# Differential self attention: heads in pairs, outputs in fours, and high parts of weights on ScalarE

### Which function is being tuned?

```python
q, v = _split_heads(x @ Wq.T), _split_heads(x @ Wv.T)
k1, k2 = _split_heads(x @ Wk1.T), _split_heads(x @ Wk2.T)
s1 = jnp.einsum('bhqd,bhkd->bhqk', q, k1) * SCALE
s2 = jnp.einsum('bhqd,bhkd->bhqk', q, k2) * SCALE
s1 = jnp.where(causal[None, None], s1, MIN_VAL)
s2 = jnp.where(causal[None, None], s2, MIN_VAL)
attn = jax.nn.softmax(s1, axis=-1) - lam * jax.nn.softmax(s2, axis=-1)
denom = jnp.maximum(jnp.sum(jnp.abs(attn), axis=-1, keepdims=True), 1e-06)
out = jnp.einsum('bhqk,bhkd->bhqd', attn / denom, v)
```

### What does the change do?

Heads go in pairs. A pair's eight score products alternate between two row tiles of 32 rows; the scores of the first query tile of both heads share a PSUM bank and get one mask product and one maximum. Two pairs are in flight in PSUM. The outputs of four heads are made together, by turns in two column tiles, from eight transposed copies. VectorE takes a pair at a time. ScalarE makes the high parts of w1 and of the shared weights, three chunks of them ahead of the layer norm's copy, and the first six high parts of w2 ahead of the heads; GpSimd keeps the low parts, three chunks of them ahead of its part of the layer norm. Buffers move to make room.

```diff
+        A_BANKS = ((S[0][:, 0], S[0][:, 1], S[1][:, 0]), (S[1][:, 1], ACC[:, 0], ACC[:, 1]))
+        def a_scores(h, t):
+            banks, e = A_BANKS[h // 2 % 2], h % 2
+            return banks[e] if t else banks[2][:, e * 2 * P:(e + 1) * 2 * P]
...
+            def split_low(src, hi, lo, k, before):
+                hi, lo = (w.rearrange("p c n -> p (c n)") for w in (hi, lo))
+                cols = slice(k * 1024, k * 1024 + 1024)
+                pool.wait_ge(w1_hi, before + k + 1)
+                nc.gpsimd.tensor_tensor(lo[:, cols], src[:, cols], hi[:, cols].bitcast(F32), op=ALU.subtract).then_inc(w1_split, 1)
+            for k in range(EARLY_SPLITS):
+                split_low(w1_sb, w1h, w1l, k, 0)
             inverse_deviation(1)
-            pool.wait_ge(scores_ready, TILES)
-            pool.wait_ge(w1_in, 16)
             pool.wait_ge(xn_ready, 2 * TT)
-            def split_weights(src, hi, lo, chunks, before):
-                hi, lo = (w.rearrange("p c n -> p (c n)") for w in (hi, lo))
-                for k in range(chunks):
-                    cols = slice(k * 1024, k * 1024 + 1024)
-                    nc.gpsimd.tensor_copy(hi[:, cols], src[:, cols]).then_inc(w1_hi, 1)
-                    pool.wait_ge(w1_hi, before + k + 1)
-                    nc.gpsimd.tensor_tensor(lo[:, cols], src[:, cols], hi[:, cols].bitcast(F32), op=ALU.subtract).then_inc(w1_split, 1)
-            split_weights(w1_sb, w1h, w1l, W1_CHUNKS, 0)
-            pool.wait_ge(aq_psum, 2)
-            pool.wait_ge(sw_in, 32)
+            for k in range(EARLY_SPLITS, W1_CHUNKS):
+                split_low(w1_sb, w1h, w1l, k, 0)
             pool.wait_ge(w1_split, W1_CHUNKS)
-            split_weights(sw1_sb.rearrange("p c n -> p (c n)"), sw1h, sw1l, SW1_CHUNKS, W1_CHUNKS)
+            for k in range(SW1_CHUNKS):
+                split_low(sw1_sb.rearrange("p c n -> p (c n)"), sw1h, sw1l, k, W1_CHUNKS)
...
+            def split_high(src, hi, k):
+                hi = hi.rearrange("p c n -> p (c n)")
+                cols = slice(k * 1024, k * 1024 + 1024)
+                copy(hi[:, cols], src[:, cols]).then_inc(w1_hi, 1)
+            act.wait_ge(w1_in, 16)
+            for k in range(EARLY_SPLITS):
+                split_high(w1_sb, w1h, k)
             norm_copy(1)
+            for k in range(EARLY_SPLITS, W1_CHUNKS):
+                split_high(w1_sb, w1h, k)
             act.wait_ge(aq_psum, 1)
             copy(aqh[:], S[0].rearrange("p u q -> p (u q)"), ASCALE).then_inc(aq_ready, 1)
             act.wait_ge(small_in, 16 * SMALL)
             for b, src in enumerate((S[1], ACC)):
                 act.wait_ge(aq_psum, b + 2)
                 nc.scalar.activation(aks[:, b, :], src.rearrange("p u q -> p (u q)"), ACT.Identity, scale=signs[:, 0:1]).then_inc(aq_ready, 1)
-            for h in range(AH + 2):
-                if h < AH:
-                    if h >= AR:
-                        act.wait_ge(a_ready, 2 * (h - AR + 1))
-                    for t, ex in ((0, ex0), (1, ex1)):
-                        n = P * (t + 1)
-                        act.wait_ge(amax_ready, 2 * h + t + 1)
-                        for br in range(2):
-                            nc.scalar.activation(ex[:, h % AR, br, :], a_bank(h, t)[:, br * n:br * n + n], ACT.Exp,
-                                                 bias=negmax[:, h, t, br:br + 1], accum_out=esum[:, t, br, h:h + 1]).then_inc(aexp_ready, 1)
-                if h == 2:
-                    act.wait_ge(w2_in, 16)
-                if 2 <= h < 2 + WR:
-                    w2_high(h - 2)
-                if h >= 2:
-                    i = h - 2
-                    act.wait_ge(aT_psum, i + 1)
-                    if i >= 2:
-                        act.wait_ge(ao_psum, i - 1)
-                    copy(aT[:, i % 2, :], MX[:, 0, 0:3 * P]).then_inc(aT_ready, 1)
+                if b == 0:
+                    act.wait_ge(sw_in, 32)
+                    for k in range(SW1_CHUNKS):
+                        split_high(sw1_sb.rearrange("p c n -> p (c n)"), sw1h, k)
+            act.wait_ge(w2_in, 16)
+            for p in range(WR):
+                w2_high(p)
+            def a_exps(h, t):
+                ex = (ex0, ex1)[t][:, h // 2 % 2, h % 2]
+                n = P * (t + 1)
+                for br in range(2):
+                    nc.scalar.activation(ex[:, br, :], a_scores(h, t)[:, br * n:br * n + n], ACT.Exp,
+                                         bias=negmax[:, h, t, br:br + 1], accum_out=esum[:, t, br, h:h + 1]).then_inc(aexp_ready, 1)
+            def aT_copy(i):
+                act.wait_ge(aT_psum, i + 1)
+                if i >= 8:
+                    act.wait_ge(ao_psum, i // 4 - 1)
+                copy(aT[i % 8][:], MX[:, 0, 0:3 * P]).then_inc(aT_ready, 1)
+            for k in range(AH // 2 + 2):
+                if k >= 2:
+                    aT_copy(2 * k - 4)
+                if k < AH // 2:
+                    if k >= 2:
+                        act.wait_ge(a_ready, 4 * (k - 1))
+                    act.wait_ge(amax_ready, 3 * k + 1)
+                    a_exps(2 * k + 1, 1)
+                if k >= 2:
+                    aT_copy(2 * k - 3)
+                if k < AH // 2:
+                    act.wait_ge(amax_ready, 3 * k + 2)
+                    a_exps(2 * k, 1)
+                    act.wait_ge(amax_ready, 3 * k + 3)
+                    a_exps(2 * k, 0)
+                    a_exps(2 * k + 1, 0)
...
+            def maxima(k):
+                for n, h in enumerate((2 * k + 1, 2 * k)):
+                    dve.wait_ge(as_psum, 3 * k + n + 1)
+                    nc.vector.tensor_reduce(negmax[:, h, 1, :], a_scores(h, 1).rearrange("p (b k) -> p b k", b=2), AX.X, ALU.max, negate=True).then_inc(amax_ready, 1)
+                dve.wait_ge(as_psum, 3 * k + 3)
+                nc.vector.tensor_reduce(negmax[:, 2 * k:2 * k + 2, 0, :], A_BANKS[k % 2][2].rearrange("p (h b k) -> p h b k", h=2, b=2), AX.X, ALU.max, negate=True).then_inc(amax_ready, 1)
+            def difference(i):
+                heads = slice(2 * i, 2 * i + 2)
+                dve.wait_ge(aexp_ready, 8 * (i + 1))
+                step(nc.vector.reciprocal(rec2[:, :, heads], esum[:, :, 1, heads]))
+                for h in (2 * i, 2 * i + 1):
+                    mark(nc.vector.scalar_tensor_tensor(ratio[:, :, h], rec2[:, :, h], neglam[:, h:h + 1], esum[:, :, 0, h], ALU.mult, ALU.mult))
+                if i >= 2:
+                    dve.wait_ge(aT_psum, 2 * (i - 1))
+                dve.wait_ge(vstep, steps[0])
+                for h in (2 * i, 2 * i + 1):
                     for t, ex, a in ((0, ex0, at0), (1, ex1, at1)):
-                        nc.vector.scalar_tensor_tensor(a[:, i % AR, :], ex[:, i % AR, 1, :], ratio[:, t, i:i + 1], ex[:, i % AR, 0, :], ALU.mult, ALU.add).then_inc(a_ready, 1)
-                    for t, a in ((0, at0), (1, at1)):
-                        dve.wait_ge(a_ready, 2 * i + t + 1)
-                        mark(nc.vector.tensor_reduce(absum[:, t, i:i + 1], a[:, i % AR, :], AX.X, ALU.add, apply_absolute_value=True))
+                        nc.vector.scalar_tensor_tensor(a[:, i % 2, h % 2, :], ex[:, i % 2, h % 2, 1, :], ratio[:, t, h:h + 1], ex[:, i % 2, h % 2, 0, :], ALU.mult, ALU.add).then_inc(a_ready, 1)
+                dve.wait_ge(a_ready, 4 * (i + 1))
+                for t, a in ((0, at0), (1, at1)):
+                    mark(nc.vector.tensor_reduce(absum[:, t, heads], a[:, i % 2], AX.X, ALU.add, apply_absolute_value=True))
+            for k in range(AH // 2 + 1):
+                if k < AH // 2:
+                    maxima(k)
+                if k:
+                    difference(k - 1)
...
-            for h in range(AH + 3):
-                if h < AH:
-                    if h >= AR:
-                        pe.wait_ge(aexp_ready, 4 * (h - AR + 1))
-                    n, r = divmod(h, SLOTS)
-                    slot = slice(32 * r, 32 * r + 32)
+            def a_dots(k):
+                n, r = divmod(2 * k, SLOTS)
+                if k >= 2:
+                    pe.wait_ge(aexp_ready, 8 * (k - 1))
+                for e, t, part, start in ((0, 0, aqh, True), (1, 1, aqh, True), (0, 0, aql, False), (0, 1, aqh, True), (1, 1, aql, False), (1, 0, aqh, False), (0, 1, aql, False), (1, 0, aql, False)):
+                    slot = slice(32 * (r + e), 32 * (r + e) + 32)
+                    w = P * (t + 1)
+                    if (e, t) == (1, 0) and part is aqh:
+                        pe.wait_ge(as_shared, k + 1)
+                    last = mm(a_scores(2 * k + e, t)[:, 0:2 * w], part[slot, n * TOK + t * P:n * TOK + t * P + P], aks[slot, :, n * TOK:n * TOK + w], start=start, stop=False)
+                    if (e, t) == (0, 0) and part is aql:
+                        last.then_inc(as_shared, 1)
+            def a_masks(k):
+                for h in (2 * k + 1, 2 * k):
```

(91 more changed lines are left out.)

### What does the profiler show before the change?

The page is one execution under the profiler, slowest core; times in us unless marked ns, Lnnn a source line. Parts: engine busy times, 40 slices in busy tenths (PEclk is TensorE's granted clock), DMA queues, the critical chain, the costliest instruction groups (busy, mean ns, idle before and its releaser), DMA issues.

```text
span 585.5 us, 6942 instructions
## 1 busy us (share of the span) xinstructions
PE 541.7 (93%) x2496; PEld 338.8 (58%) x2496; DVE 353.1 (60%) x543; ACT 280.7 (48%) x486; POOL 336.9 (58%) x227
## 2 busy tenths in 40 slices
PE   4999999999989999999999999994939999699997
PEld 3777774545545554545445456543715554489997
DVE  3488865667657777557777153334396656425886
ACT  2868643524577453776635455440235644123552
POOL 2433618775878988689987876563992000301441
PEclk9999999999999999999999999996855555769999
DMA  6222020000000000000022600009100000000000
GB/s 197 73 72 73 1 81 8 0 2 0 0 1 2 0 0 2 0 1 1 2 80 81 270 1 0 2 7 361 64 0 0 1 1 0 1 0 1 2 1 19
DMA packets 11642, 20.59 MB, mean 35 GB/s; under 512 B 1110, under 2 KB 7896, under 8 KB 11224
## 3 DMA queue, kind: packets, MB, share of 16 engines
q1 hardware_dynamic: 11608, 20.15, 9.8%
HBM read 19.88 MB, written 0.26 MB: 34 GB/s over the span
## 4 chain that ended last, share of the span: by engine, by line
PE 84%; DVE 9%; ACT 3%; DMA 1%; issue 1%; POOL 0%; SPq 0%; ACTq 0%; DVEq 0%
PE ACC L1073 18%; PE S L1062 10%; PE S L1063 10%; PE S L1217 5%; PE ACC L1259 5%; PE MX L966 5%; PE MX L981 4%; PE S L1004 4%; DVE mpart L723 3%; PE S L1016 3%; PE MX L1186 3%; PE S L1166 2%; PE S L1150 2%; PE MX L1177 2%; PE S L935 2%; DMA wq_sb<-wq_dram 1%
## 5 line engine op out<-in xcount | busy, mean ns | idle before, releaser
L407 POOL TENSOR_TENSOR sum_p<-sum_p,probs 128x512 f32<-128x512 f32 (+1 forms) x124 | 220.2, 1776 | 55.6 <-ACT probs L565 40.0
L565 ACT ACTIVATE probs<-S 128x1024 f32<-128x1024 f32 x128 | 126.2, 1026 | 131.0 <-PE S L1063 128.7
L723 DVE TENSOR_REDUCE mpart<-MX 128x2 f32<-128x1024 f32 x112 | 136.9, 1223 | 74.6 <-PE MX L966 45.2
L1073 PE MATMUL ACC<-probs,V 128*64 128x512 f32 x512 | 123.5, 604 | 0.0
L1062 PE MATMUL S<-Q,K 128*128 128x512 f32 x256 | 104.0, 406 | 3.0 <-ACT Q L474 2.5
L1063 PE MATMUL S<-Q,K 65*128 65x512 f32 x256 | 101.4, 396 | 0.0
L768 DVE TENSOR_TENSOR ACC<-ACC,probs 128x512 f32<-128x512 f32 x65 | 45.2, 696 | 37.1 <-ACT probs L565 37.0
L1062 PEld LDWEIGHTS S<-Q,K 128*128 128x128 f32 x256 | 48.4, 189 | 27.1 <-issue 5.7
L1073 PEld LDWEIGHTS ACC<-probs,V 128*64 128x64 f32 x512 | 31.2, 136 | 54.0 <-issue 41.8
L468 POOL TENSOR_TENSOR w2hl<-w_sb,w2hl 128x256 fp32r<-128x256 f32 x32 | 23.7, 742 | 62.1 <-ACT w2hl L474 62.1
L1063 PEld LDWEIGHTS S<-Q,K 65*128 65x128 f32 x256 | 48.6, 190 | 9.0
(11 more groups left out here) (208 smaller groups left out, 957.3 us busy)
## 6 DMA issues: line engine op xcount, KB each, us to landing
w_sb<-w_dram SPq DMA_DIRECT2D x2, 4096.0 KB, 13.2
raw<-ctxT_dram SPq DMA_DIRECT2D x8, 512.0 KB, 3.2
sw_sb<-sw_dram SPq DMA_DIRECT2D x2, 1024.0 KB, 13.4
wq_sb<-wq_dram SPq DMA_DIRECT2D x1, 1024.0 KB, 7.5
wo_sb<-wo_dram SPq DMA_DIRECT2D x1, 1024.0 KB, 5.0
awk_sb<-awk_dram SPq DMA_DIRECT2D x2, 512.0 KB, 5.0
awq_sb<-awq_dram SPq DMA_DIRECT2D x1, 512.0 KB, 3.7
xs<-x_dram SPq DMA_DIRECT2D x1, 256.0 KB, 2.7
```

What stands on the lines that cost most here:

```text
L407: nc.gpsimd.tensor_tensor(total[:, cols], total[:, cols], probs[:, T % RING, cols], op=ALU.add).then_inc(psum_added, 1)
L565: nc.scalar.activation(probs[:, T % RING], S[T % 2].rearrange("p u q -> p (u q)"), ACT.Exp, scale=XSCALE).then_inc(probs_ready, 1)
L723: nc.vector.tensor_reduce(mpart[:, c, 2 * u:2 * u + 2], src[:], AX.X, ALU.max).then_inc(mx_reduced, 1)
L1073: last = mm(ACC[HD * b:HD * b + HD, 0, :], V[:, t, g * HD:g * HD + HD], probs[:, T % RING, b * 512:b * 512 + 512], start=(t == 0), stop=(t ...
```

### How long did it take before?

| what | value |
|---|---|
| time, median of 3 runs (lowest, highest) | 582.07 us (581.57, 585.79) |
| the profiled execution: time, span | 587.33 us, 585.5 us |
| busy over the span | TensorE 93%, VectorE 60%, ScalarE 48%, GpSimd 58% |
| stretch 450 to 460 us: busy TensorE, VectorE, ScalarE, GpSimd | 10.00, 6.35, 6.46, 1.59 us |
| granted TensorE clock there | 0.50 |
| first scores, last output matmul ends | 423.3 us, 499.0 us |
| a head's ratio and its two differences, from 441 us on | 0.21 us, 0.75 us |
| GpSimd's last split of w1 and sw1 ends | 439.9 us |
| ScalarE idle ahead of 406.68 us and ahead of 413.90 us | 14.2 us, 6.8 us |

### What was predicted before the run?

The prediction took TensorE, at a granted clock of 0.50, to set the end while the heads run. It summed 17 us from pairs and 8 us from the start, less 1 us, to 24 us saved: 558 us, range 551 to 567.

### Faster or slower?

Change in run time: -4.5%.

The changed kernel takes 556.53 us (four runs, 554.66 to 558.40) against 582.11 us for the kernel before (four runs beside them). The ratio is 0.955, with a 95% interval of 0.950 to 0.960: 25.6 us less. The executions of the kernel before fall into two groups, 581.0 to 582.2 us at a mean granted clock of about 0.919 and 584.8 to 587.3 us at 0.911 to 0.915, and both traces of it are of the longer group, so that a difference of traces can exceed a difference of medians by 3 to 6 us.

A forecast was written before the change was run, and what follows sets the result against it.

The forecast's parts named there:

- TensorE sets the end, at 0.50: While the sixteen heads run: one head takes 4.17 us of the chain of waits, all TensorE at granted clock 0.50.
- Neighbouring tiles overlap, which saves 17 us over seven pairs: In the heads: a pair's scores fall from 3.14 to about 1.6 us, its outputs from 2.84 to about 1.5 us.
- VectorE needs 5.3 us a pair, a pair will take 5.9 us: In the heads: VectorE and TensorE become level at about 5.3 us a pair; some waiting makes it 5.9 us.
- The start saves about 9 us, of which 8 are kept: First two heads: GpSimd through the splits near 425 us, not 440, so VectorE's differences wait less; 9 us, 8 kept.
- The batched outputs give back 1 us: At the end of the heads: copies of the last heads and the batched output cost perhaps 1 us.

### Why was the prediction right, and which step of it was not?

The forecast was 558 us with a range of 551 to 567 us, and 556.5 us was measured. The total was right; the sum under it was not. The gain put down to overlap was too large and a gain by the clock was left out, and the two cancelled: that the total came out so close is luck.

**The main cause of the measured gain.** It is the pairwise order of the heads, together with the full clock that TensorE is granted in it. With only the weight split moved the kernel took 576.8 us. With the heads in pairs, but both heads of a pair in one row tile and the outputs made two heads at a time in one column tile, so that neighbouring products never lie in different tiles, it took 560.2 us: 16.5 us less for the same products. At the low clock the order gives little: at a granted clock of 0.50 a pair without its outputs took 5.2 us without overlap (scores begin at 433.24 and again at 438.47 us in the like kernel with outputs in fours), and two heads took 2 x (1.57 + 0.54 + 0.64) = 5.5 us before, so the order by itself gives an estimated 2 us over eight pairs. The rest goes with the clock: headwise, it was 0.50 from 430 to 480 us; pairwise without overlap, it was 1.00 from 440 to 460 us, and a pair then took 4.83 us, VectorE's time, against 8.3 us for two heads before. No run holds the clock fixed, so that this last split of the 16.5 us is worked out and not shown, and why the clock rises in this order stays open.

**"TensorE sets the end, at 0.50."** Right for the kernel before. The prediction carried the 0.50 into the changed kernel without saying so, and this is the step that failed. In the changed kernel the clock is 0.76 from 440 to 450 us and 0.75 from 450 to 460 us, and TensorE no longer sets the end alone.

**"Neighbouring tiles overlap, which saves 17 us over seven pairs."** The overlap was there, as forecast: a pair's scores took 1.65 us (1.6 forecast) against 2.93 us in one tile, and the outputs of two heads 1.35 us (1.5 forecast) against 2.84 us. Its worth was not 17 us. With the outputs made two heads at a time, putting the scores of a pair in two row tiles took the time from 560.2 to 552.9 us, 7.3 us. Part of that goes with the clock too, which from 460 to 470 us was 0.66 in the first of the two and 1.00 in the second. Making the outputs four heads at a time in two column tiles then took it from 552.9 to 556.5 us: this part of the change gained nothing. Together the overlap is worth about 4 us by this count, and 6.5 us by another, the changed kernel against the same order without overlap (563.1 us). The term that was missing, order and clock, made up for it.

**"VectorE needs 5.3 us a pair, a pair will take 5.9 us."** VectorE needs 4.83 us where it sets the pace. Two pairs took 10.2 us in the chain of the changed kernel, 5.1 us a pair: better than forecast, as the clock rose. ScalarE, for which the sum has no term, is in that chain with its exponentials, 3.1 us of the 10.2.

**"The start saves about 9 us, of which 8 are kept."** The mechanism was right: VectorE's ratio and differences with both inputs in SBUF ran at 0.21 and 0.75 us once GpSimd was done, at 1.93 and 3.63 us beside it, and GpSimd was done at 424.2 us (425 forecast). Its size depends on where it is measured: with the split put back in the changed kernel the time rose by 8.4 us, with the split moved alone in the kernel before it fell by 4.9 us. Against the longer executions of the kernel before, from which the forecast read its rows, it is 8.4 us as well: the heads took 75.7 us in them and 67.3 us with the split moved alone.

**"The batched outputs give back 1 us."** No run tests the last copies by themselves. Outputs of four heads at a time instead of two were 3.6 us slower by the medians (556.5 against 552.9 us), but the ranges of four runs each overlap (554.7 to 558.4 and 551.8 to 556.4 us), so that the sign is likely and the size is not known.

The steps, each upon the one before it, by medians of different sessions: 581.6 us, less 4.9 for the split, less 16.5 for the pairwise order and its clock, less 7.3 for the two row tiles, plus 3.6 for the outputs in fours, is 556.5 us. The second step also holds the first six high parts of w2, which moved ahead of the heads, and the shared masks and maxima, and no run takes these apart. In another order the steps would come out otherwise, as 8.4 against 4.9 us for the split shows.

### What carries over to other kernels?

When a stage is bound by TensorE at a granted clock of 0.50, write the forecast for both levels of the clock: a change of order alone can move it, and then the next engine is the limit and packing more tiles brings nothing (here VectorE, 4.83 us a pair with the scores in one row tile and in two). Do not gather work to pack it better before checking that the engine is still the limit: outputs in fours side by side overlapped as planned, 2.70 instead of 5.68 us, and the kernel was no faster than with outputs by pairs (556.5 against 552.9 us). And to test an overlap, put both operands in the same tile; changing the order of the instructions left it in place for the scores and in part for the outputs.

### What did the runs show of the hardware that was not expected?

TensorE started a matmul ahead of one that stood before it in the program, when it lay in another row tile: in the run with scores head by head the sixth product of a pair started at 432.36 us, the fourth at 432.77 us. The overlap survived, 1.66 us for the eight against 1.65 us. So what is said of the kernel before, that every engine takes its work in program order, does not hold for the starts of TensorE's products in different tiles.

A TensorE that is busy without a gap can stay at 1.2 GHz: in the kernel with the split moved alone it was busy 10.00 of 10 us from 430 to 480 us at a granted clock of 0.50. In the pairwise kernels the same products, in another order, were followed by a rise to 2.4 GHz: without overlap and with outputs by pairs, at about 439.2 us, after scores, then transposes, masks and transposes, with the first outputs under way (from 438.5 us on); in the changed kernel at about 444.8 us, after its first group of outputs (which ended at 444.2 us). And with gaps it can stay at 2.4 GHz: in the changed kernel with outputs by pairs TensorE was busy 6.75 us from 450 to 460 us at a granted clock of 1.00. The Trainium skill, page "TensorE: Matmul & The Clock Gate", section "What's actually happening", has the clock set by how busy TensorE has been recently. By the busy time of the profile's rows this does not hold here; the measurement decides. What in the order makes the difference no run here separates.
